# Dummy transposes on TensorE in the waits between the context's last products and the first steps of grouped attention

## The chip, the cores and the metric

The kernel runs on one core of one Trainium2 chip, as one launch. The metric is the device time of that launch in microseconds (us).

## The reference

The whole program is two transformer layers on a 128 x 256 input `x`: grouped attention over a context of 12544 rows, relative self-attention, six local layers, a biased attention over the same context, a gated recurrence and a mixture of experts. The change lies at the seam between the keys and values of the context and the grouped attention of the first layer, so that is what is shown:

```python
q = (x @ Wq.T).reshape(Bx, Sx, NKV, rep, HD)            # 128 rows, 4 groups, 4 heads each, 16 wide
k = (context @ Wk.T).reshape(Bx, Tx, NKV, HD)           # 12544 rows
v = (context @ Wv.T).reshape(Bx, Tx, NKV, HD)
scores = jnp.einsum('bsgrd,btgd->bgrst', q, k) * scale
attn = jax.nn.softmax(scores, axis=-1)
out = jnp.einsum('bgrst,btgd->bsgrd', attn, v)
return out.reshape(Bx, Sx, NH * HD) @ Wo.T
```

Here `x` is the layer-normed input, `context` is `ctx_1024`, and the result is added to `x` ahead of the next part. The biased attention of the second layer uses the same context with its own weights; its keys and values are made in the same pass and parked in HBM.

## The kernel before

The program is a row of stages. Each builds one instruction stream per engine, with semaphores between them, and a barrier of all engines ends it. `context_and_shared_attention` is one such stage, in two halves, with no barrier between them.

**First half: keys and values.** The context comes in 14 chunks of 896 rows. For each chunk, TensorE (PE) makes six key products (line 490) and seven value products (line 499, six matmuls each) into banks 0 to 5 of PSUM, in turn. ScalarE (ACT) copies them out (line 621, and line 628, which counts `v_kept`), and VectorE (DVE) takes the low parts of the keys. Between them PE scores the first two heads against keys that are ready (`first`, line 480, into banks 6 and 7), and DVE keeps the largest score of each piece (line 664, which counts `scan_maxed`). There are `FIRSTS` of these scans, and the last chunk's `LAST_SLOTS` hold the last four.

**Second half: attention.** Heads are worked off in pairs, `SETS` = 8 of them. For a pair, two things are done to all keys:

- a *scan* (`scan`, line 515) multiplies the queries of one head with two pieces of 512 keys, into two banks (0 and 1, or 2 and 3, in turn). DVE takes the row maximum (`top`, line 696). That gives the largest score of a pair of heads before its exponentials begin;
- a *step* (`turned_scores`, line 543, then `weigh`, line 560) makes the scores again, keys on the partitions, with the maximum already taken off. They lie in banks 4 to 6. ACT takes the exponential of two tiles of 512 columns (line 643), and `weigh` multiplies them with the values and sums in bank 7.

While pair h is in its steps, pair h+1 is scanned: the order of PE is written out by hand, one step and about one scan in turn, `STEPS` = 25 steps for a pair. `lower` (line 527) turns the negated maxima into a row for the queries, and DVE adds it to the queries (line 718). `fold` (line 569) sums the four lanes of a pair that is done.

**The seam.** PE's stream after the last chunk is: wait for `v_kept` (all value products copied out), wait for `scan_maxed` (all first scans reduced), then `HEADSTART` = 4 scans. `lower(0)` stands behind the first of them. Scan 1 waits for the reduction of scan 0, scan 2 for DVE's addition to the queries, scan 3 for the reduction of scan 1, and so on: each waits until the bank pair two slots back has been read. Then come `turned_scores(0)` and the loop over the steps; its first round holds two scans (numbers 4 and 5), `turned_scores(1)` and `weigh(0)`; its second, scan 6, `turned_scores(2)` and `weigh(1)`. `turned_scores(0)` waits for DVE's addition; `weigh(0)` for two exponentials.

On GpSimd (POOL) the seam has a copy of the last values, two copies of values into place (line 438) and a fill of the next group's keys (line 440). On the SP queue the loads of the next group's keys (line 410) are paced by the count of scans: the r-th of six waits for 1 + 3r scans.

A transpose of 128 x 128 on PE, as in `Norm.turn` (line 185), is a matmul with the identity matrix `c.ident`. The local transformer has a helper `stay_awake` (line 1222) which issues n of them, of `c.ident` itself, into a bank that nobody reads.

Of the kernel before, what the change touches and what calls it, by code (L numbers as in the profile page):

```python
# [12 lines left out]
P = 128  # L13
# [209 lines left out]
def context_and_shared_attention(nc, c):  # L223
# [23 lines left out]
    def lowered_after(i):  # L247
        return i // AU if i % AU == 0 else SETS - 1 if i == SCANS - 1 else None
# [17 lines left out]
    with ExitStack() as ctx:  # L266
# [39 lines left out]
        def blocks(m):  # L306
            return range(2 * m, min(2 * m + 2, NB))
# [16 lines left out]
        scanned, scan_maxed = c.sem("first_scanned"), c.sem("first_scan_maxed")  # L324
# [7 lines left out]
        FIRSTS = len(SLOTS) * pairs  # L332
# [113 lines left out]
        def _(pe):  # L446
# [58 lines left out]
            def scan(i):  # L505
                h, ch, r, at, wide = UNITS[i]
                g, head = h * SET // GRP, h * SET % GRP + r
                n = slot["scan", i]
                if i % AU == 0 and h * SET % GRP == 0:
                    pe.wait_ge(keys_in[g % 2], 96 * (g // 2 if g % 2 == 0 else g // 2 + 1))  # L510
                if n >= 2:
                    pe.wait_ge(a_maxed, n - 1)
                for side in range(2):
                    lo = SIDE * side
                    mm = pe.matmul(pair[n % 2][:, side, 0:wide], c.qa[lo:lo + ROWS, g, head * S:(head + 1) * S],  # L515
                                   gkeys[g % 2][lo:lo + ROWS, at:at + wide], start=True, stop=True)
                mm.then_inc(a_made, 1)
                if lowered_after(i) is not None:
                    lower(lowered_after(i))

            def lower(h):
                n = slot["lower", h]
                pe.wait_ge(neg_ready, h + 1)
                if n >= 2:
                    pe.wait_ge(a_maxed, n - 1)
                for r in range(SET):
                    mm = pe.matmul(pair[n % 2][0:QR, 0, r * S:(r + 1) * S], c.gqa_neg[:, h * SET % GRP + r, :], c.ident[:, :], start=True, stop=True)
                mm.then_inc(m_made, 1)

            def turned_scores(t):  # L530
                h, m = divmod(t, STEPS)
                g = h * SET // GRP
                if m == 0:
                    pe.wait_ge(a_maxed, slot["lower", h] + 1)
                for side in range(2):
                    n = SINGLES * h + 2 * m + side
                    if n >= TURNED:
                        pe.wait_ge(exped, n - TURNED + 1)
                for b in blocks(m):
                    for side in range(2):  # L540
                        n = SINGLES * h + 2 * m + side
                        lo = SIDE * side
                        mm = pe.matmul(c.bank(4 + n % TURNED)[:, (b % 2) * SETW:(b % 2 + 1) * SETW],  # L543
                                       gkeys[g % 2][lo:lo + ROWS + 1, b * P:(b + 1) * P], qb[h % 2][lo:lo + ROWS + 1, :], start=True, stop=True)
                        if b == blocks(m)[-1]:
                            mm.then_inc(b_made, 1)
# [17 lines left out]
            def fold(h):  # L564
# [4 lines left out]
                    mm = pe.matmul(pair[n % 2][:, 0, r * VM:(r + 1) * VM], kept[h % 2][:, r * S:(r + 1) * S], c.lane_fold[:, :], start=True, stop=True)  # L569
                mm.then_inc(fold_made, 1)  # L570

            pe.wait_ge(v_kept, BLK * n_chunks)
            pe.wait_ge(scan_maxed, FIRSTS)
            for i in range(HEADSTART):
                scan(i)
            turned_scores(0)
            for t in range(SETS * STEPS):
                if folded_at(t) is not None:
# [9 lines left out]
        def _(act):  # L588
# [21 lines left out]
            for ch, i, par in chunks():  # L610
                if ch + 1 < n_chunks:
                    split(ch + 1)
                if ch + 1 == n_chunks:
                    act.wait_ge(ctx_low, n_chunks)
                    act.activation(probT[0][:, 0, 0:1], c.eps[:, 0:1], ACT.Exp)
                if i > 0:
                    act.wait_ge(k1_stored[par], 16 * SPLIT * i)
                    act.wait_ge(k2_stored[par], 16 * SPLIT * 2 * KT * i)
                for u, (m, _, r, n) in enumerate(k_units):
                    act.wait_ge(k_made, KU * ch + u + 1)  # L620
                    act.copy(keys[par][0:m, 0, r, n * HC:(n + 1) * HC], unit_bank(ch, u)[0:m, 0:HC]).then_inc(k_high, 1)  # L621
                for b in range(BLK):
                    act.wait_ge(v_made, BLK * ch + b + 1)
                    if b == 0 and par == 0 and i > 0:
                        act.wait_ge(v_stored, 16 * i)
                    if b == 0 and i > 0:
                        act.wait_ge(v1_kept, ch - 1)
                    act.copy(vals[:, :, par * BLK + b, :], unit_bank(ch, KU + b)[:, 0:W].rearrange("p (h d) -> p h d", d=HD)).then_inc(v_kept, 1)  # L628
# [20 lines left out]
        def _(dve):  # L649
# [26 lines left out]
            for ch, i, par in chunks():  # L676
                if ch + 1 < n_chunks:
                    split(ch + 1)
                if i > 0:
                    dve.wait_ge(k1_stored[par], 16 * SPLIT * i)  # L680
                    dve.wait_ge(k2_stored[par], 16 * SPLIT * 2 * KT * i)
                for u, (m, _, r, n) in enumerate(k_units):
                    cols = slice(n * HC, (n + 1) * HC)
                    dve.wait_ge(k_high, KU * ch + u + 1)
                    dve.tensor_tensor(keys[par][0:m, 1, r, cols], unit_bank(ch, u)[0:m, 0:HC], keys[par][0:m, 0, r, cols].bitcast(F32),  # L685
                                      ALU.subtract).then_inc(k_low, 1)
                    for s in scans_after_keys(ch, u):
                        first(*s)
                for b in range(BLK):
                    for s in scans_in(i, par, b):  # L690
                        first(*s)

            def top(i):
                h, ch, r, _, wide = UNITS[i]
                dve.wait_ge(a_made, i + 1)
                dve.tensor_reduce(chunk_max[h % 2][:, r, ch:ch + 1], pair[slot["scan", i] % 2][:, :, 0:wide], AX_XY, ALU.max).then_inc(a_maxed, 1)  # L696
                if i % AU == AU - 1:
                    negate(h, slot["scan", i])
                if lowered_after(i) is not None:
                    lower(lowered_after(i))  # L700
# [1729 lines left out]
```

## Time and profile before

| | us |
|---|---|
| median of 3 runs | 1404.29 |
| lowest and highest run | 1402.70, 1418.48 |
| the profiled execution, its own time | 1405.84 |
| its span, first to last instruction | 1404.1 |
| granted clock of TensorE, mean of the span | 0.957 |

The rows are of the profiled execution. Time lies on the axis of its span, which begins at its first instruction; 1.7 us of its own time lie around the span. The granted clock is a share of TensorE's full speed: 1.00 is 2.4 GHz and 0.50 is 1.2 GHz. PE stands for TensorE's matmuls, PEld for its weight loads. A group's time in a timeline runs from the first start to the last end, and a matmul's end is modelled: one matmul takes longer than the distance to the next. The idle time in brackets is that of the engine just before the group, with what ended it.

### The profile page before, as it was taken

To read this page: it belongs to the slowest core of one execution; us is meant where nothing else is said; L and a number is where in the kernel's file an instruction comes from. 1 tells how busy PE (TensorE), PEld (TensorE's weight loads), DVE (VectorE), ACT (ScalarE), POOL (GpSimd) and SP (SyncE) were. 2 spreads that over 40 slices of the span, in tenths; PEclk is the share of its full clock that TensorE was granted. 3 is DMA by queue.
4 is the path that set the end of the run, shared out by engine and by line. 5 is a ranking of instruction groups with operands and counts; after the bars stand their busy time and mean duration, and the time that the engine had idled before them with its cause. 6 is when DMAs were issued, how large, how long until landed. Compare 5 with 4: busy or idle time off the path is not lost. (4 is left out here: it accounts for less than half of the span.)

```text
span 1404.1 us, 30932 instructions
## 1 busy us (share of the span) xinstructions
PE 1279.8 (91%) x12015; PEld 924.0 (66%) x12015; DVE 923.8 (66%) x1890; ACT 849.7 (61%) x1543; POOL 106.6 (8%) x168
## 2 busy tenths in 40 slices
PE   5999998999999976999898986899999999997588
PEld 5988885555555434656765764577777777775488
DVE  6355545899999514654665464899999999972510
ACT  4555553787888861443543451588888888885232
POOL 3000002000000001110111011000000000000100
PEclk9999998999999987999999997799999999998889
DMA  3998985513150016452344207799999999938140
GB/s 120 296 297 291 299 275 174 70 17 54 25 110 2 2 41 268 198 180 90 119 149 167 102 0 314 262 360 367 351 374 348 366 366 355 377 108 309 80 150 35
DMA packets 84897, 276.25 MB, mean 197 GB/s; under 512 B 10077, under 2 KB 53473, under 8 KB 78465
## 3 DMA queue, kind: packets, MB, share of 16 engines
q1 hardware_dynamic: 84768, 274.48, 56.4%
q8 instruction: 88, 1.44, 0.4%
q14 instruction: 41, 0.33, 0.1%
HBM read 229.36 MB, written 45.09 MB: 195 GB/s over the span
## 5 line engine op out<-in xcount | busy, mean ns | idle before, releaser
L643 ACT ACTIVATE ctx_tiles_then_probT<-banks 128x512 f32<-128x512 f32 (+1 forms) x400 | 213.7, 586 | 60.4 <-PE banks L543 60.0
L2219 ACT ACTIVATE biased_scores<-biased_scores,biased_neg_max 128x896 f32<-128x896 f32 x224 | 234.6, 1048 | 20.6 <-DVE biased_neg_max L2256 20.6
L2250 DVE CUSTOM_DVE_ANT_0 biased_scores<-banks,biased_scores 128x896 f32<-128x896 f32 x224 | 243.4, 1089 | 0.0
L2172 PE MATMUL banks<-ident,biased_scores 128*128 128x128 f32 x1568 | 221.2, 281 | 3.6 <-ACT biased_probT L2226 3.5
L696 DVE TENSOR_REDUCE gqa_chunk_max<-banks 128x1 f32<-128x1024 f32 (+1 forms) x182 | 209.4, 1162 | 22.3 <-PE banks L515 17.8
L2172 PEld LDWEIGHTS banks<-ident,biased_scores 128*128 128x128 f32 x1568 | 169.7, 142 | 57.3 <-issue 57.3
L2226 ACT COPY biased_probT<-banks 128x512 f32<-128x512 f32 x224 | 131.2, 586 | 53.4 <-PE banks L2172 51.2
L2263 DVE COPY biased_probT<-banks 128x384 f32<-128x384 f32 x224 | 124.4, 555 | 32.8 <-PE banks L2172 29.2
L2186 PE MATMUL banks<-biased_probT,biased_wq_then_v 128*32 128x128 f32 x3136 | 119.6, 276 | 0.7 <-DVE biased_probT L2263 0.7
L490 PE MATMUL banks<-ctx_parts_then_keys,kv_parts_then_qb 128*128 128x448 f32 (+1 forms) x504 | 107.2, 370 | 0.0
L2186 PEld LDWEIGHTS banks<-biased_probT,biased_wq_then_v 128*32 128x32 f32 x3136 | 89.5, 109 | 19.6 <-issue 18.6
L490 PEld LDWEIGHTS banks<-ctx_parts_then_keys,kv_parts_then_qb 128*128 128x128 f32 (+1 forms) x504 | 85.9, 172 | 17.7 <-issue 1.9
L499 PE MATMUL banks<-kv_parts_then_qb,ctx_parts_then_keys 128*128 128x320 f32 x588 | 93.9, 313 | 1.8 <-DVE keys_out L685 1.8
L499 PEld LDWEIGHTS banks<-kv_parts_then_qb,ctx_parts_then_keys 128*128 128x128 f32 x588 | 87.4, 188 | 6.8 <-issue 4.0
L2157 PE MATMUL banks<-biased_keys,biased_q_high 32*128 32x448 f32 x448 | 65.0, 487 | 12.9 <-DVE biased_unit_max L2250 10.6
L628 ACT COPY _then_weights_then_v_raw<-banks 128x320 f32<-128x320 f32 x98 | 41.6, 426 | 58.0 <-PE banks L499 56.5
L621 ACT CAST keys_out<-banks 128x448 fp32r<-128x448 f32 (+1 forms) x84 | 44.3, 530 | 47.5 <-PE banks L490 47.4
L560 PE MATMUL banks<-ctx_tiles_then_probT,gqa_wq_then_v 128*32 128x256 f32 x784 | 66.0, 403 | 0.0
L685 DVE TENSOR_TENSOR keys_out<-banks,keys_out 128x448 fp32r<-128x448 f32 (+1 forms) x84 | 48.8, 614 | 26.0 <-ACT keys_out L621 26.0
L1241 PE MATMUL banks<-loc_wqkv,loc_tT 128*128 128x512 f32 x144 | 65.1, 610 | 0.0
L560 PE MATMUL banks<-ctx_tiles_then_probT,ts_and_q_then_v_and_kept 128*32 128x256 f32 x784 | 63.8, 391 | 0.3 <-ACT ts_and_q_then_v_and_kept L634 0.2
L659 DVE TENSOR_TENSOR ctx_parts_then_keys<-ctx_tiles_then_probT,ctx_parts_then_keys 128x1792 fp32r<-128x1792 f32 x14 | 28.3, 2025 | 50.8 <-ACT ctx_parts_then_keys L604 50.8
(354 smaller groups left out, 1826.7 us busy)
## 6 DMA issues: line engine op xcount, KB each, us to landing
biased_scores<-in_bias SPq DMA_DIRECT2D x112, 896.0 KB, 7.1
keys_scratch<-keys_out SPq DMA_DIRECT2D x140, 224.0 KB, 3.4
biased_keys<-keys_scratch SPq DMA_DIRECT2D x16, 1568.0 KB, 10.3
loc_wqkv<-in_loc_Wqkv SPq DMA_DIRECT2D x6, 3072.0 KB, 10.0
biased_scores<-in_moe_W SPq DMA_DIRECT2D x13, 1024.0 KB, 6.8
ctx_tiles_then_probT<-in_ctxT SPq DMA_DIRECT2D x14, 896.0 KB, 6.3
values_scratch<-_then_weights_then_v_raw SPq DMA_DIRECT2D x7, 1792.0 KB, 7.4
_then_weights_then_v_raw<-values_scratch SPq DMA_DIRECT2D x16, 784.0 KB, 9.8
```

What stands on the lines that cost most here:

```text
L490: mm = pe.matmul(unit_bank(ch, u)[0:m, 0:HC], wk_part[:, a, k, w0:w0 + m], ctx_part[par][:, b, k, n * HC:(n + 1) * HC], start=(t == 0), st ...
L499: mm = pe.matmul(unit_bank(ch, KU + b)[:, 0:W], ctx_part[par][:, x, k, b * P:(b + 1) * P], wv_part[:, w, k, :], start=(t == 0), stop=(t == ...
L560: mm = pe.matmul(acc[VW * lane:VW * (lane + 1), :], gv[g % 2][:, side * NB + b, :], probT[n % PT][:, b % 2, :], start=(b < 2), stop=(b >= ...
L643: act.activation(probT[n % PT].rearrange("p b s -> p (b s)")[:, 0:wide], c.bank(4 + n % TURNED)[:, 0:wide], ACT.Exp).then_inc(exped, 1)
L696: dve.tensor_reduce(chunk_max[h % 2][:, r, ch:ch + 1], pair[slot["scan", i] % 2][:, :, 0:wide], AX_XY, ALU.max).then_inc(a_maxed, 1)
L1241: mm = pe.matmul(c.bank(b), tT[:, k, :], wqkv[:, k, u * 512:(u + 1) * 512], start=(k == 0), stop=(k == KT - 1))
L2172: mm = pe.transpose(turn_bank[u][:, (b - b0) * S:(b - b0 + 1) * S], region(e)[:, b * P:(b + 1) * P], c.ident[:, :])
L2186: mm = pe.matmul(acc[h % 2][VW * lane:VW * (lane + 1), 0:S], v[h % 2][:, k, :], probT[(e + j // BLK) % RING][:, j % BLK, :], start=(k < 4) ...
L2219: act.activation(region(e), region(e), ACT.Exp, bias=neg_max[h % 2][:, 0:1]).then_inc(exped, 1)
L2226: act.copy(probT[e % RING][:, b0:b1, :].rearrange("p b s -> p (b s)"), turn_bank[u][:, 0:(b1 - b0) * S]).then_inc(prob_kept[u], 1)
L2250: dve.tensor_tensor_reduce(part, c.ps[:, first:first + 2, 0:HALF_RUN], part, 1.0, LOWEST, ALU.add, ALU.max, unit_max[h % 2][:, n:n + 1]).t ...
L2263: dve.tensor_copy(probT[e % RING][:, b0:b1, :].rearrange("p b s -> p (b s)"), turn_bank[u][:, 0:(b1 - b0) * S]).then_inc(prob_kept[u], 1)
```

## The change

A helper `stay_awake(n)` is added to the stage. It issues n transposes of the identity matrix into columns 0 to 127 of bank 7. It is called in five places, with 17 transposes in all: five behind the wait for `scan_maxed`, which now comes ahead of the wait for `v_kept`; six behind scan 0 (and `lower(0)`); and three behind each of scans 1, 2 and 3, the last three being ahead of `turned_scores(0)`. They carry no semaphore. Nothing is removed.

```diff
--- before.py
+++ after.py
@@ -569,10 +569,17 @@
                     mm = pe.matmul(pair[n % 2][:, 0, r * VM:(r + 1) * VM], kept[h % 2][:, r * S:(r + 1) * S], c.lane_fold[:, :], start=True, stop=True)
                 mm.then_inc(fold_made, 1)
 
+            def stay_awake(n):
+
+                for _ in range(n):
+                    pe.transpose(c.bank(7)[:, 0:P], c.ident[:, :], c.ident[:, :])
+
+            pe.wait_ge(scan_maxed, FIRSTS)
+            stay_awake(5)
             pe.wait_ge(v_kept, BLK * n_chunks)
-            pe.wait_ge(scan_maxed, FIRSTS)
             for i in range(HEADSTART):
                 scan(i)
+                stay_awake(6 if i == 0 else 3)
             turned_scores(0)
             for t in range(SETS * STEPS):
                 if folded_at(t) is not None:
```

## Rows read from the trace of the kernel before

**Rows 1.** The page: busy time, and the clock in 40 slices of 35.1 us

```profile
PE 1279.8 (91%) x12015; PEld 924.0 (66%) x12015; DVE 923.8 (66%) x1890; ACT 849.7 (61%) x1543; POOL 106.6 (8%) x168
...
PEclk9999998999999987999999997799999999998889
```

**Rows 2.** Stretches: us, then busy us and (instructions) per engine, clock, DMA

```profile
235.50:238.90 3.40, 2.00 (x11) 1.05 (x10) 2.30 (x5) 0.43 (x1) 2.75 (x3) 1.00 0.59 204
238.90:252.60 13.70, 12.55 (x78) 6.27 (x78) 10.10 (x9) 6.15 (x12) 6.01 (x2) 0.50 0.88 171
252.60:280.00 27.40, 27.29 (x294) 14.54 (x294) 24.35 (x25) 21.96 (x43) 0.00 (x0) 1.00 0.37 46
```

**Rows 3.** Timeline of PE: start us, us, operation, [idle before <- releaser]

```profile
233.53 2.03 PE L499 MATMUL banks<-kv_parts_then_qb,ctx_parts_then_keys 128*128 128x320 f32 x12
236.08 0.49 PE L515 MATMUL banks<-gqa_keys,gqa_qa 48*128 48x512 f32 x2 [0.52 <-ACT _then_weights_then_v_raw L628]
236.50 0.69 PE L527 MATMUL banks<-ident,gqa_neg 128*113 128x128 f32 x4
237.89 0.82 PE L515 MATMUL banks<-gqa_keys,gqa_qa 48*128 48x512 f32 x4 [0.70 <-DVE gqa_chunk_max L696]
239.71 0.80 PE L515 MATMUL banks<-gqa_keys,gqa_qa 48*128 48x512 f32 x2 [0.99 <-DVE gqa_chunk_max L696]
240.30 0.63 PE L543 MATMUL banks<-kv_parts_then_qb,gqa_keys 49*128 49x256 f32 x4
240.84 0.79 PE L515 MATMUL banks<-gqa_keys,gqa_qa 48*128 48x512 f32 x2
241.97 0.80 PE L515 MATMUL banks<-gqa_keys,gqa_qa 48*128 48x512 f32 x2 [0.34 <-DVE gqa_chunk_max L696]
...
253.93 0.51 PE L515 MATMUL banks<-gqa_keys,gqa_qa 48*128 48x512 f32 x2
...
265.28 0.50 PE L515 MATMUL banks<-gqa_keys,gqa_qa 48*128 48x512 f32 x2
```

**Rows 4.** Timeline of DVE, the same stretch

```profile
233.65 1.09 DVE L664 TENSOR_REDUCE gqa_chunk_max<-banks 128x1 f32<-128x896 f32 x1 [0.57 <-PE banks L480]
...
236.61 1.22 DVE L696 TENSOR_REDUCE gqa_chunk_max<-banks 128x1 f32<-128x1024 f32 x1 [0.74 <-PE banks L515]
237.76 0.41 DVE L718 TENSOR_TENSOR kv_parts_then_qb<-banks,gqa_qa 113x256 fp32r<-113x256 f32 x1
238.43 5.75 DVE L696 TENSOR_REDUCE gqa_chunk_max<-banks 128x1 f32<-128x1024 f32 x5 [0.26 <-PE banks L515]
244.97 1.23 DVE L696 TENSOR_REDUCE gqa_chunk_max<-banks 128x1 f32<-128x1024 f32 x1 [0.79 <-PE banks L515]
```

**Rows 5.** Timeline of ACT, the same stretch

```profile
235.60 0.43 ACT L628 COPY _then_weights_then_v_raw<-banks 128x320 f32<-128x320 f32 x1 [0.45 <-PE banks L499]
240.97 1.08 ACT L643 ACTIVATE ctx_tiles_then_probT<-banks 128x512 f32<-128x512 f32 x2 [4.94 <-PE banks L543]
```

**Rows 6.** Timeline of PE, dummy transposes of the local transformer

```profile
582.12 2.07 PE L1222 MATMUL banks<-ident 128*128 128x128 f32 x17
...
584.28 0.49 PE L1222 MATMUL banks<-ident 128*128 128x128 f32 x3
```

**Rows 7.** Stretch of transposes alone, columns as in rows 2

```profile
582.80:590.10 7.30, 7.30 (x62) 6.63 (x60) 6.06 (x27) 5.75 (x27) 0.00 (x0) 1.00 0.00 0
```

**Rows 8.** Timeline of PE, transposes at half clock

```profile
1324.06 0.63 PE L1600 MATMUL banks<-ident,rec_wk 128*128 128x128 f32 x2
1324.49 1.06 PE L1611 MATMUL banks<-_then_weights_then_v_raw 128*128 128x128 f32 x4
```

**Rows 9.** Timelines of SP and PE, keys of the next group

```profile
244.93 14.89 SPq L410 DMA_DIRECT2D ctx_parts_then_keys<-keys_scratch  x6
...
272.81 0.49 PE L515 MATMUL banks<-ctx_parts_then_keys,gqa_qa 48*128 48x512 f32 x2
```

**Rows 10.** Timeline of PE, the first products of the next stage

```profile
523.78 6.33 PE L921 MATMUL banks<-x_normedT,_then_weights_then_v_raw 128*128 128x128 f32 x32 [0.59 <-DVE x_normedT L191]
```

## The prediction

> **What bounds the kernel now.** I read the page first: PE is busy for 91% of the span, far ahead of DVE (66%) and ACT (61%), and the granted clock is full but for a few slices [rows 1]. The change touches one place only, so the rest of the reading is of that place. The table of stretches gives the clock: it is 1.00 up to about 238.90 and 0.50 (1.2 GHz) from there to 252.60, that is for 13.7 us, in which PE is busy for 12.55; behind it the clock is full again [rows 2]. In the 3.4 us ahead of the fall PE is busy for 2.00 only. The timeline of PE shows why: waits of 0.52, 0.70 and 0.99 us stand ahead of scans 0, 1 and 3 [rows 3]. The first is for ACT's last copy, which ends at 235.60 + 0.43 = 236.03 [rows 5]; the others are for DVE's reductions [rows 4].
>
> What does the half clock cost? From 253.93 to 265.28 PE begins nine scans, one per step, so a step at full clock takes 11.35 / 9 = 1.26 us, with no idle time of PE between. The six from 241.97 (scan 5) to 253.93 (scan 11) take 11.96, where 6 x 1.26 = 7.57 would do [rows 3]. DVE shows the same from its side: its five reductions from 238.43 are back to back, 1.15 us each, and then it waits (0.79 ahead of the next) [rows 4]. So up to about 243 DVE sets the pace, and from there PE does, at half clock.
>
> **The change, term by term.**
>
> *The price of a dummy.* The same instruction stands in the local transformer: 3 in 0.49 us, of which the last one's latency is 0.27, so 0.11 us each [rows 6]. At half clock two transposes of the same shape are followed after 0.43, so 0.215 each [rows 8].
>
> *Five behind the last product.* PE's last product starts near 235.25 (twelve in 2.03 us, one per 0.15, ending at 235.56) and has streamed at 235.40. The reduction they wait for ended at 233.65 + 1.09 = 234.74 [rows 4], so that wait holds nothing. 5 x 0.11 = 0.55 brings PE to 235.95; scan 0 waits for ACT until 236.08. Hidden by 0.13 us. If the cover fails, scan 0 is at most 0.1 late, and the whole chain behind it too.
>
> *Six behind scan 0 and `lower(0)`.* The four matmuls of `lower` start at 236.50 and end at 237.19, the last of them has streamed near 237.03. 6 x 0.11 = 0.66 gives 237.69; scan 1 waits for DVE until 237.89 [rows 3]. Hidden by 0.2.
>
> *Three behind scan 1.* Scan 1 starts at 237.89, and the next scan follows it after some 0.33 (four matmuls in 0.82, one's latency 0.49). Dummies until about 238.55, scan 2 then, and its product is there at 239.05. DVE is busy with scan 1 until 238.43 + 1.15 = 239.58. Hidden by 0.5. The three behind scan 2 end near 239.2, ahead of the release at 239.71: hidden.
>
> *Three behind scan 3.* These stand ahead of `turned_scores(0)`. Scan 3 goes at 239.71 as before (DVE releases it), takes 0.33 where it took 0.59 at half clock, and the dummies 0.33: `turned_scores(0)` starts at 240.37 against 240.30, but needs about 0.33 in place of 0.54. So scan 4 is free to go at 240.70, ahead of the 240.84 that it has now. ACT's first exponential is not later than its 240.97 [rows 5]. Cost nothing; what it would cost at half clock is a rival below.
>
> *The clock.* With 17 dummies, the waits of 0.52 and 0.70 are filled, and of the 0.99 ahead of scan 3 about 0.6. What is still open is about 0.5 ahead of scan 3 and, at full clock, about 0.7 ahead of scan 5, which DVE holds until 241.97. I take it that the clock now stays full. What speaks for it is that transposes alone hold it elsewhere: over 582.80 to 590.10 PE does 62 matmuls, nearly all of them dummies and other transposes, and the clock stays at 1.00 [rows 7].
>
> The Trainium skill says otherwise ("TensorE: Matmul & The Clock Gate", Part 4: PE-mode transpose): a transpose does not count as PE being busy in the way a matmul does, so the full clock does not engage. The trace of the local transformer speaks against it, at 1.00 for 7.3 us [rows 7]. By the trace the sum below holds; by the page the clock falls as it does now, which is the first rival.
>
> *The gain.* Scan 5 stays at 241.97, set by DVE. From there steps take 1.26: scan 6 at 243.23. Scan 6 also needs scan 4's reduction, over at 238.43 + 4 x 1.15 = 243.03, so PE isn't held. Scan 11 stands at 241.97 + 7.57 = 249.54 instead of 253.93: 4.4 us. DVE can follow, its reductions need 1.15 to 1.22 against 1.26. This gain lies on PE's chain, and nothing behind absorbs it: the next group's keys are the only transfer that must come in time. Their six issues end at 259.82 now, and they are used at 272.81 [rows 9]. The last waits for the 16th scan, so it moves forward by the same 4.4, and the use too. The margin stays 13 us, less landing. The first ones wait for POOL's fill, which ends at 244.9 whatever PE does; they come due together, and have 23 us left.
>
> *Sum.* 0 for the dummies, -4.4 for the clock: the profiled execution of 1405.84 (span 1404.1 and 1.7 around it) would take 1401.4. The median of the runs is 1404.29, 1.55 below it; the same step from there gives 1399.9, and I say 1400.0. Bounds: the gain is at most 4.4 and the 0.34 that PE still waits ahead of scan 5 [rows 3], and it is nothing, or a small loss, if the clock falls all the same.
>
> **The rivals.**
>
> *The clock falls anyway, and the dummies run at half speed (the other side).* The place is the three dummies between scan 3 and `turned_scores(0)`. If the clock is at 0.50 from 238.90 as now, they take 3 x 0.215 = 0.65 and go ahead of `turned_scores(0)` at 240.30 and scan 4 at 240.84. Scan 4's reduction then starts 0.45 late (241.49 + 0.80 against 241.84), while scan 5 loses only 0.06, because DVE held it. If the fall comes ahead of the six, they take 1.29 against a hole of 0.86, another 0.43. So +0.1 to +1.1, and I take +0.6: 1404.9. It decides as soon as the clock is below full at scan 4. For it: the openings that are left, and that the clock here fell although no wait had been longer than 0.70. Against it: rows 7. The page's rule on transposes gives just this time.
>
> *The clock falls later, or for a shorter while.* The dummies carry it past scan 3, and it falls in the openings ahead of scans 4 and 5, which hold no dummy. Then fewer of the six slow steps are saved, each worth (11.96 - 7.57) / 6 = 0.73. With two saved, the gain is 1.5: 1402.8. For it: the opening of 0.7 ahead of scan 5. Against it: what precedes the fall now is PE at 2.00 of 3.40 us busy [rows 2], and the new order adds 1.5 us of dummies to just that stretch.
>
> *The work behind meets the clock otherwise.* The clock's changes are not tied to an instruction: at 252.6 it rose in the middle of a group, and at 238.90 it fell amid scans. Moving the later stages by 4.4 us can put more or less of them at half clock. The nearest case: the 32 matmuls at 523.78, 6.33 us, now nearly all at half clock, would take about 3.2 at full [rows 10]. So 3 us either way on top of the gain: 1397 or 1403. For it: the slices with a lower clock from 491 to 562 and from 842 to 913 [rows 1]. Against it: such places gain as often as they lose.
>
> **How the numbers follow.** The forecast (clock full, 1398.5 to 1401.5) has 0.70. The clock falls anyway: 0.10. It falls later: 0.08. The later work meets it otherwise: 0.12, half of it on each side. The range is 1396.5 to 1405.0: it takes in 1397, 1403 and most of the first rival. What a measurement of this kernel can tell from no change is about 2%, 28 us; all cases lie within 9 us of 1404.29. So within 2% has 0.98, and either side 0.01.
>
> **What would show it.** In the profile of the changed kernel: a group of 17 transposes of the identity in this stage; granted clock 1.00 from 222 to 280, and a mean of 0.962 instead of 0.957 (13.7 us at half are 0.005 of the span); scan 0 still at about 236.1, scan 5 at 242.0, scans 1.26 apart from there; DVE's waits of 0.8 to 0.9 between 244 and 253 gone. The end of the stage, and each stage behind it, comes 4.4 earlier. I am wrong if the clock still falls between 236 and 252, if scan 0 or scan 1 comes over 0.2 later than now, or if the stage's gain is there and the end of the span does not show it.

## The result, and the profile after

The changed kernel takes 1403.6 us in the median of 20 runs (1398.7 to 1416.4), the kernel before 1408.2 in the median of 20 (1402.7 to 1424.7). The ratio of their runs is 0.9945, 95% interval 0.9922 to 0.9969, so about 8 us faster on the mean and 4.6 on the median, well within 2%. A ratio leaves out the slow runs, those over 1.5% above the fastest of their kernel; medians, means and counts here take in all runs. The forecast was 1400.0 in a range of 1396.5 to 1405.0. The kernel before was shown with three runs only; twenty put its median at 1408.2 instead of 1404.3.

The profiled execution after takes 1405.11 us (span 1403.4), hardly less than the 1405.84 of before. The page, the same lines as [rows 1]:

```profile
PE 1281.0 (91%) x12035; PEld 926.7 (66%) x12035; DVE 923.6 (66%) x1890; ACT 850.2 (61%) x1543; POOL 106.8 (8%) x168
...
PEclk9999999999999986999999997799999999998889
```

PE has 20 matmuls more: 5 + 6 + 3 x 3 is 20, and the 17 of the text ahead of the result is a slip in adding up (each place was reckoned with its own number, so none of the times depends on it). The table of stretches, columns as in [rows 2]:

```profile
33.10:36.50 3.40, 3.40 (x15) 3.40 (x15) 2.33 (x5) 0.85 (x2) 0.46 (x2) 0.53 0.57 122
...
220.80:227.70 6.90, 6.90 (x19) 4.49 (x20) 2.93 (x4) 1.07 (x2) 0.00 (x0) 0.52 0.39 95
...
235.50:238.90 3.40, 3.20 (x19) 2.24 (x18) 2.26 (x3) 0.85 (x2) 0.00 (x0) 1.00 0.89 295
238.90:252.60 13.70, 13.03 (x117) 8.07 (x115) 11.83 (x14) 6.52 (x13) 8.77 (x4) 1.00 0.63 171
252.60:280.00 27.40, 27.28 (x298) 14.43 (x290) 24.89 (x25) 22.42 (x43) 0.00 (x0) 1.00 0.59 72
```

From 238.90 to 252.60 the granted clock is 1.00, where it was 0.50. But this execution lost time ahead of the seam, at half clock near 33 and from 220.8 to 227.7. The timeline of PE (as [rows 3]):

```profile
238.11 2.03 PE L499 MATMUL banks<-kv_parts_then_qb,ctx_parts_then_keys 128*128 128x320 f32 x12
239.98 0.71 PE L575 MATMUL banks<-ident 128*128 128x128 f32 x5
240.65 0.50 PE L515 MATMUL banks<-gqa_keys,gqa_qa 48*128 48x512 f32 x2
241.08 0.69 PE L527 MATMUL banks<-ident,gqa_neg 128*113 128x128 f32 x4
241.61 0.82 PE L575 MATMUL banks<-ident 128*128 128x128 f32 x6
242.47 0.49 PE L515 MATMUL banks<-gqa_keys,gqa_qa 48*128 48x512 f32 x2
242.90 0.55 PE L575 MATMUL banks<-ident 128*128 128x128 f32 x3
243.38 0.49 PE L515 MATMUL banks<-gqa_keys,gqa_qa 48*128 48x512 f32 x2
...
244.72 0.55 PE L575 MATMUL banks<-ident 128*128 128x128 f32 x3
245.20 0.50 PE L543 MATMUL banks<-kv_parts_then_qb,gqa_keys 49*128 49x256 f32 x4
245.53 0.39 PE L515 MATMUL banks<-gqa_keys,gqa_qa 48*128 48x512 f32 x2
246.55 0.50 PE L515 MATMUL banks<-gqa_keys,gqa_qa 48*128 48x512 f32 x2 [0.62 <-DVE gqa_chunk_max L703]
...
247.78 0.51 PE L515 MATMUL banks<-gqa_keys,gqa_qa 48*128 48x512 f32 x2
```

and that of DVE, whose waits of [rows 4] behind the fifth reduction are gone (twelve stand in a row now):

```profile
243.01 14.11 DVE L703 TENSOR_REDUCE gqa_chunk_max<-banks 128x1 f32<-128x1024 f32 x12 [0.26 <-PE banks L515]
```

The seam starts 4.6 us later here than in before and gives back 4.5, which is why the two profiled spans are nearly the same. To compare executions, starts have to be taken from the last value product (its last matmul of line 499). For this and all later traces, in us (the last column goes to the start of the last matmul of the last fold; in e4, e11 and e12 scan 30 and the last fold also hold a pause of TensorE that is told of in the last section):

```
                     last     from there to                              to the
                     product  scan 0   4      5      6     11     30     last fold
before               235.25    0.82  5.59   6.72   8.88  18.68  43.32   278.1
e1_before_again      235.53    0.82  5.60   6.73   8.89  19.69  46.13   280.9
e2_order_only        239.00    0.91  5.68   6.81   8.97  17.94  42.53   277.3
e8_before_last_pair  237.96    0.82  5.59   6.72   8.88  19.69  55.91   296.8
after                239.83    0.83  5.71   6.72   7.96  14.28  38.88   273.6
e6_after_again       238.00    0.83  5.72   6.73   7.98  14.28  38.88   273.6
e13_after_control    237.39    0.83  5.72   6.73   7.96  14.27  38.87   273.7
e3_first_eleven      235.02    0.83  5.60   6.73   8.68  18.56  43.19   278.0
e4_last_nine         234.59    0.91  5.79   6.81   8.04  14.35  40.39   289.8
e9_doubled           235.21    1.33  7.73   7.97   9.73  16.00  40.61   275.4
e7_after_last_pair   238.16    0.83  5.73   6.74   7.99  14.30  38.90   279.8
e10_pair_change      235.75    0.83  5.71   6.73   7.97  14.28  39.50   277.3
e11_keys_wait        233.85    0.82  5.70   6.72   7.95  14.28  40.66   275.4
e12_both             236.35    0.82  5.72   6.73   7.96  14.27  43.14   281.0
```

### The profile page after: what moved, and what is told of

It reads as the page before. It is cut to its first block and busy times, and to the rows that moved or that the text cites. A ratio compares the mean times of both kernels' runs of the same rounds, so it can differ in the third digit from the quotient of the medians.

```text
span 1403.4 us, 30971 instructions
## 1 busy us (share of the span) xinstructions
PE 1281.0 (91%) x12035; PEld 926.7 (66%) x12035; DVE 923.6 (66%) x1890; ACT 850.2 (61%) x1543; POOL 106.8 (8%) x168
## 5 line engine op out<-in xcount | busy, mean ns | idle before, releaser
L628 ACT CAST keys_out<-banks 128x448 fp32r<-128x448 f32 (+1 forms) x84 | 44.4, 531 | 48.9 <-PE banks L490 48.8
## 6 DMA issues: line engine op xcount, KB each, us to landing
loc_wqkv<-in_loc_Wqkv SPq DMA_DIRECT2D x6, 3072.0 KB, 10.2
```

## The experiments

Theory A: the gain is the full clock in the steps behind the seam. B: it comes from the new order of the two waits. C: the dummies cost time where they stand. D, formed after the result: the dummies also make the long runs rarer; the expectations of e6 and e8 put the long runs down to the last pair of heads at half clock. I call a run long when it is above 1412 us. Each kernel was run 12 times, with 35 runs of before per chip between them; a ratio is that to before on the same chip.

**e1_before_again**: no edit.

> The kernel before, unchanged, run as if it were a change. Theory A (the clock falls at the seam and the slow steps are what the dummies save): no difference to before, ratio within 0.997 to 1.003, and its profile shows the clock at 0.50 again somewhere in the first steps of grouped attention, though the stretch may be shorter or longer than the 13.7 us of the first profile; that length is what spreads the runs of before from 1402 to 1425 us. Theory B (the clock has nothing to do with the spread): the stretch is 13.7 us again while the time is another.

Measured: 1414.9 us, ratio 0.9992 (0.9956 to 1.0027). The clock falls at the same point and stays down for 20.4 us instead of 13.7:

```profile
235.60:239.00 3.40, 2.19 (x12) 1.05 (x10) 2.10 (x5) 0.43 (x1) 2.57 (x3) 1.00 0.53 184
239.00:259.40 20.40, 19.08 (x122) 9.33 (x120) 13.99 (x12) 9.45 (x18) 6.19 (x2) 0.50 0.91 153
```

So the stretch has no fixed length, as A has it. It does not set a run's time by itself: this execution took 1405.99 us, as the first one did, because the stages behind the last fold gave back what the seam lost (887.8 us here, 890.7 there). The same kernel now spreads from 1402.4 to 1431.0 us, and the mean clock falls with the time, from 0.959 to 0.930.

**e2_order_only**:

```diff
-            stay_awake(5)
...
-                stay_awake(6 if i == 0 else 3)
```

> The two waits of TensorE at the seam stand in the new order, and there is no dummy. Theory A: same as before, 0 us, and the clock falls in the first steps as in before. Theory B (the order of the waits gives the gain, since scan_maxed is consumed early): about 4 us faster than before, clock unchanged.

Measured: 1407.3 us, ratio 0.996 (0.9922 to 0.9999). By time alone B isn't ruled out. The trace rules it out for the 4.4 us: scans 0 to 6 start where they do in before or 0.09 later, and the clock is low for 10.2 us again:

```profile
243.80:254.00 10.20, 9.52 (x64) 4.63 (x62) 7.54 (x7) 4.80 (x9) 4.85 (x1) 0.51 0.80 150
```

The fastest run, 1402.9, is no faster than the 1402.8 of before. Whether the order has a part in the long runs stays open: 4 of 12 runs are long here, 24 of 35 of before on this chip.

**e3_first_eleven** and **e4_last_nine**, each with one part of the dummies:

```diff
-                stay_awake(6 if i == 0 else 3)
+                stay_awake(6 if i == 0 else 0)
```

```diff
-            stay_awake(5)
...
-                stay_awake(6 if i == 0 else 3)
+                stay_awake(0 if i == 0 else 3)
```

> The five and the six dummies only, the nine behind scans 1 to 3 left out. Theory A: these fill the waits of 0.5 and 0.7 us and leave some 1.0 and 0.9 us open ahead of scan 3 and scan 5. If they alone hold the clock, 4 to 5 us faster than before; if the nine are needed, the clock falls in some executions and the gain is 0 to 3 us on the median. I expect 2 to 4 us. Theory C (the nine are dead weight on the path ahead of the first step): this one is faster than the full change by up to 0.3 us.

> The nine dummies behind scans 1 to 3 only, the first eleven left out. Theory A: the waits of 0.5 and 0.7 us stay open, the later ones are partly filled; the clock falls in about half of the executions, 0 to 3 us faster than before on the median. Theory C: if the clock falls, the last three run at half speed ahead of the first step, and it is 0.1 to 1 us slower than before.

Measured: the eleven alone give nothing, 1416.1 us, ratio 0.9992 (0.9949 to 1.0035), a miss of my 2 to 4 us. They only put the fall off: it comes at 242.0, behind the openings ahead of scans 3 to 5. This is the prediction's second rival, come true where the last nine are missing. The stretches:

```profile
235.00:242.00 7.00, 4.93 (x34) 3.23 (x34) 5.61 (x8) 1.51 (x3) 6.08 (x4) 1.00 0.77 258
242.00:252.20 10.20, 10.20 (x70) 4.69 (x68) 6.81 (x6) 5.10 (x10) 2.67 (x1) 0.50 0.94 124
```

The last nine alone give 1412.0 us, ratio 0.9962 (0.9925 to 0.9999), and two of the twelve runs are at 1401, where the fastest of all runs of before is 1402.3. Six of the twelve are long. In its profile the clock holds through the seam, scan 11 at 14.35. So this one execution did without the first eleven; whether all do wasn't traced. But the clock falls at the last change of pairs, and stays down for the whole last pair:

```profile
440.00:472.40 32.40, 31.11 (x332) 16.82 (x332) 29.54 (x30) 25.35 (x49) 0.00 (x0) 1.00 0.01 2
472.40:512.00 39.60, 39.60 (x274) 16.26 (x270) 0.58 (x3) 24.22 (x46) 0.00 (x0) 0.50 0.00 1
```

Its timeline of PE has a step (lines 543 and 560) every 1.73 us there:

```profile
489.89 0.79 PE L543 MATMUL banks<-kv_parts_then_qb,ctx_parts_then_keys 49*128 49x256 f32 x4
490.62 1.08 PE L560 MATMUL banks<-ctx_tiles_then_probT,ts_and_q_then_v_and_kept 128*32 128x256 f32 x8
491.62 0.79 PE L543 MATMUL banks<-kv_parts_then_qb,ctx_parts_then_keys 49*128 49x256 f32 x4
```

At full clock such a step takes 1.25, set by ACT, so this costs 25 x 0.48 = 12 us. It is a second place where the clock can fall, and what the next kernels were built for. PE waits 0.82 us there for DVE (`lower`); the profile of after has the same wait of 0.8, and there the clock stays full, so what sets the fall off isn't shown.

**e6_after_again** and **e13_after_control**: the changed kernel, no edit, on two more chips.

> The changed kernel again, beside runs of before on the same chip. Theory A (the full clock through the first steps, 4.4 us): the fastest runs of the two differ by 4 us (1398.7 against 1402.7), and the median by 4 to 5 us, 1404 to 1412 according to how often the last pair of heads runs at half clock. Theory D (the dummies at the seam also change how often the last pair of heads is slow): the share of runs above 1412 us is clearly smaller than in before, and the median differs by 7 us or more.

> The changed kernel as it is, as the control of the three others on the same chip: fastest run 1398.5, median 1400 to 1404, 0 to 2 of 12 runs above 1412.

Measured: 1400.9 and 1402.4 us, ratios 0.9926 (0.9890 to 0.9963) and 0.9952 (0.9911 to 0.9994). The fastest runs are 1398.6 and 1399.9, against 1402.6 and 1402.3 of before beside them: 4.1 and 2.4 us, where A had 4. The medians are 14.5 and 10.8 us apart, more than the 4 to 5 of A alone. Of all 44 runs of the changed kernel 3 are above 1412 us, of 137 of the kernel before 80. So both signs of D are there, fewer long runs and a median over 7 us lower; they don't tell where the long runs are made.

**e7_after_last_pair** and **e8_before_last_pair**: three dummies in each of the last 25 steps, once on the changed kernel, once on the kernel before.

```diff
+                if t >= (SETS - 1) * STEPS:
+                    for _ in range(3):
+                        pe.transpose(c.bank(1)[:, 0:P], c.ident[:, :], c.ident[:, :])
                 weigh(t)
```

> The changed kernel and three more dummies in each of the last 25 steps, where no scans are left, ahead of the weighing. Theory A with the second place (the clock can fall at the change of pairs near 472 us and then doesn't rise again for the whole last pair, 25 steps of 1.73 in place of 1.25 us, 12 us): no run above 1410 us, median 1399 to 1403, so 10 to 13 us faster than before on this chip. Its rival (the dummies take time that ACT's pace doesn't hide): each step 0.1 to 0.3 us longer, 3 to 8 us lost, median above 1404 with no tail.

> The kernel before with the three dummies in each of the last 25 steps, and none at the seam. The difference between this and e7_after_last_pair is the seam alone, with the other place held in both. Theory A: this one is 4 to 5 us slower than e7_after_last_pair, 1403 to 1407, without runs above 1412. Theory D: it is slower by 4.4 and its tail is gone too, since the tail is made in the last pair and not at the seam; if runs above 1412 remain here and not in e7, the seam makes them.

Measured: 1407.6 and 1416.1 us. e7's rival came true: its last fold starts 6.2 us later than in after, 0.25 for each step, the cost of the dummies, and its fastest run is 1405.8. Three of its runs are above 1410, where A had none. The pair tells what the seam is worth with the last pair held in both: 8.5 us on the median, not the 4 to 5 expected. Of e8's runs nine are above 1412 (up to 1426), of e7's one (1412.9); with 6.2 us taken off for the dummies in the last pair, which both have, it is five against none. So D as it was expected, with the long runs made in the last pair, is wrong: the seam itself makes long runs, and e8's trace, which is of its longest run, shows how. The table of stretches has the half clock for 44.4 us, and the timeline of PE still has 2.16 us from scan to scan 30 us behind the fall:

```profile
235.50:240.80 5.30, 4.00 (x24) 2.81 (x22) 3.14 (x6) 1.28 (x3) 1.95 (x2) 1.00 0.44 150
240.80:285.20 44.40, 43.13 (x278) 20.81 (x276) 27.45 (x24) 21.00 (x39) 6.82 (x3) 0.51 0.52 88
```

```profile
270.60 0.79 PE L515 MATMUL banks<-gqa_keys,gqa_qa 48*128 48x512 f32 x2
271.20 0.63 PE L543 MATMUL banks<-kv_parts_then_qb,gqa_keys 49*128 49x256 f32 x4
271.75 1.08 PE L560 MATMUL banks<-ctx_tiles_then_probT,gqa_wq_then_v 128*32 128x256 f32 x8
272.76 0.79 PE L515 MATMUL banks<-gqa_keys,gqa_qa 48*128 48x512 f32 x2
```

Scan 30 comes at 55.91 there and at 38.90 in e7: 17.0 us, nearly all of the 17.95 between the two profiled runs.

**e9_doubled**: `stay_awake(10)`, `stay_awake(12 if i == 0 else 6)`.

> The change with twice as many dummies in each of its five places: 10, 12, 6, 6 and 6. By the prices of the prediction (0.11 us each, holes of 0.68, 0.86, 1.2, 0.7 and 0.3) the ten delay scan 0 by 0.5 us, the twelve scan 1 by another 0.5, and the last six the first step by 0.3 to 0.6, partly hidden: 1.2 to 1.6 us slower than the full change at the end of the seam, which the trace must show. If it is no slower there, the terms that I put at nothing have more room than I said; if the change itself had already cost something, this one costs the full 20 x 0.11 = 2.2 us.

Measured: 1405.1 us. Scan 0 is 0.50 later than in after, scan 11 and the last fold are 1.7 later, just above the 1.2 to 1.6 expected and below the 2.2 of dummies that cost their full time. So C is true of dummies beyond the waits, and the twenty fill most of what the waits hold. Four of the twelve runs are above 1412, though the clock of its trace is full from the seam to the last fold; why wasn't found.

**e10_pair_change**, **e11_keys_wait** and **e12_both** were tries for a better kernel: dummies at the changes of pairs, dummies in the wait for key pieces ahead of the seam, and both.

```diff
-                pe.wait_ge(neg_ready, h + 1)
                 if n >= 2:
                     pe.wait_ge(a_maxed, n - 1)
+                    for _ in range(6):
+                        pe.transpose(pair[n % 2][:, 1, 0:P], c.ident[:, :], c.ident[:, :])
+                pe.wait_ge(neg_ready, h + 1)
```

```diff
+                if n == len(SLOTS) * (pairs - 2):
+                    pe.wait_ge(scan_maxed, n)
+                    for _ in range(24):
+                        pe.transpose(c.bank(7)[:, 0:P], c.ident[:, :], c.ident[:, :])
                 if n % len(SLOTS) == 0:
                     pe.wait_ge(c.gqa_pieces_in[i % 2], 96 * (i // 2 + 1))
```

> The changed kernel and six dummies at each of the seven changes of pairs, in the 0.8 us in which TensorE waits for the negated maxima ahead of `lower`. Theory A with a second place (what makes the runs above 1412 us that the changed kernel still has is a fall of the clock at the last change of pairs): no run above 1410 us, fastest run 1398.5 as before, since the wait hides the dummies; a run's time is then set by what happens ahead of the seam alone. Its rival (the dummies there are late on the path, 7 x 0.1 to 0.3 us): fastest run 1399.5 to 1401.

> The changed kernel and 24 dummies (2.6 us) in the wait of 3.4 us for the first group's key pieces, in the last chunk ahead of the seam. Theory A: the clock no longer falls there (3.4 to 6.8 us at half clock in every profile so far), the last value product starts 1.5 to 3.5 us earlier, and the median is 1.5 to 3 us below that of the changed kernel on the same chip. Rival (the transfer ends the wait and PE catches up anyway, or the dummies keep PE from keys that came early): same as the changed kernel, or up to 1 us slower.

> Both of these additions to the changed kernel. Theory A: the fastest run 1396 to 1397.5, median 1396 to 1400, and nothing above 1410; it is the fastest of all kernels of this study.

Measured: 1405.2, 1407.5 and 1407.8 us, beside 1402.4 of e13 on the same chip. None beats the changed kernel's median, and all three expectations failed: e11 was to gain 1.5 to 3 us and is 5.1 slower, e12 was to be the fastest of all. e10's rival was right in kind, but its fastest run of 1402.6 is beyond the 1401 that it gave. e10 loses 3.7 us up to the last fold: only the last of the seven changes has an open wait of 0.8, at the six others the dummies push the work back by 0.6 each. None of its runs is above 1412, but 3 of 44 is too rare to be shown gone by 12 runs, and e12, with the same dummies, has three of twelve above 1412 again. So nothing shows that the changes of pairs make the long runs that are left. In e11's trace the last product starts at 233.85, earlier than in any other, and the clock is 1.00 from 200 on:

```profile
200.00:217.00 17.00, 16.65 (x105) 15.11 (x103) 6.28 (x9) 8.13 (x17) 0.56 (x1) 1.00 0.84 249
217.00:236.00 19.00, 18.08 (x97) 13.64 (x98) 12.01 (x15) 5.12 (x11) 1.25 (x2) 1.00 0.49 142
```

That is what the 24 dummies were made for, but it isn't shown to be their doing. Without them the clock falls near 220 in eleven traces and not in e4's, where the last product starts at 234.59; with them it falls in neither of two (e11 and e12). The expectation's "in every profile so far" overlooked e4. The profiled span of e11 is the shortest of all, 1397.3. But five of its twelve runs are above 1412, up to 1431.7; which place made those wasn't profiled and stays open.

## Why the prediction was right

**The place and the mechanism.** Right. In the three profiles of the changed kernel, and in the five of kernels that have its twenty dummies or more, the clock is full for at least 28 us from the last product on. In all four traces without dummies at the seam it fell, e2 with the new order of the waits among them, and in e3, with eleven, it fell later. The first rival is ruled out here, and with it, for this seam, the Trainium skill's rule that the full clock does not engage for transposes ("TensorE: Matmul & The Clock Gate", Part 4: PE-mode transpose): at a granted clock of 1.00 from 238.90 to 252.60 the trace disagrees with it.

**The gain in one execution.** Right: scan 5 was to stay (6.72 from the last product, measured 6.72), scan 6 to come 7.98 behind it (7.96), scan 11 at 14.29 (14.28). The profiled pair gains 4.4 there [rows 3] and 4.5 at the last fold.

**The price of the dummies.** Hidden, as said, but with less room. A group of three takes 0.48 us from its start to the next scan (242.90 to 243.38), not the 0.33 of three times 0.11, and starts 0.43 behind a scan, not 0.33. Counted from the last product, the first step comes 0.32 later than in before, not 0.07, and scan 4 comes 0.12 later instead of 0.14 earlier. DVE's release of scan 5 swallows it.

**The sum.** The term that was mis-sized is the gain of the clock, "4.4 us". It was taken from one execution, in which the clock came back after 13.7 us, as if that were a property of the kernel. Four traces without dummies at the seam have 10.2, 13.7, 20.4 and 44.4 us, and reach scan 30 at 42.5, 43.3, 46.1 and 55.9, against 38.87 or 38.88 in the three of after: gains of 3.7, 4.4, 7.3 and 17.0, 8.1 on the mean. The measured mean gain of 20 runs against 20 is 7.9 (1411.4 against 1403.5). These two agree, but four traces are few, and the largest of the four is of the longest of twelve runs (e8), so part of the agreement may be chance.

**The number.** In part luck. The measured 1403.6 lies in the stated range, but above the 1398.5 to 1401.5 that had a chance of 0.70, at a place that the prediction had for two of its rivals. The start was taken from three runs and was 3.9 us too low. The step of 4.3 from there and the 4.6 between the medians agree, but on the two other chips the same two kernels are 10.8 and 14.5 apart: with 7 of 20, 19 of 35 and 22 of 35 long runs the median of before is 1408.2, 1413.3 and 1415.4, and the prediction had no term for that.

**Later work meets the clock otherwise.** This is no rival but a part of every execution, and work ahead of the seam meets it otherwise too, by more. The last product starts anywhere from 234.6 to 239.8 in kernels that are the same up to there, in step with the time at half clock near 33 and 220 (none in e4, 10.2 us in after); in after it was 4.6 us later than in before. Behind the last fold the time is 887.8 to 891.5 us in all of them.

**The signs.** The clock is full from 227.7 on, not from 222, and its mean is 0.959, not 0.962, since this execution had more of the half clock ahead of the seam; e6 and e13 have 0.963 and 0.962. The end of the stage did not come 4.4 earlier on the axis (the last fold starts at 513.10, in before at 513.04), only counted from the last product.

## What to carry to other kernels

When TensorE's clock falls at a seam, what it costs is how long it stays down behind the seam, and here that went from 10.2 to 44.4 us. Take several profiles before putting a figure on it, and compare stretches from a fixed instruction, not from the start of the span. In these runs dummies paid only inside waits that another engine ends: twenty of them in this seam's waits gave 8 us on the mean, while 36 where PE had no wait cost 3.7, and 75 in steps with little slack cost 6.2.

## What the runs showed that I had not expected

- Steps at half clock can go on at half clock though PE hardly waits. PE is busy for 43.13 of 44.40 us in e8's trace, and 39.60 of 39.60 in e4's, and the granted clock is 0.51 and 0.50 all the while. In e3 it came back after 10.2 us, all of them busy. What ended such a stretch sooner or later isn't shown.
- In three of the fourteen traces (e4, e11 and e12) PE pauses once in this stage for 1.2 to 1.6 us with nothing that ends it, in e11 in the middle of the eight matmuls of one group. In e12 the clock then falls to 0.50 for 3.4 us (264.7 to 268.1). All three have edited code, but so have others without it; the cause was not tested. The lines are e11's:

```profile
258.88 0.63 PE L564 MATMUL banks<-ctx_tiles_then_probT,gqa_wq_then_v 128*32 128x256 f32 x5
260.66 0.62 PE L564 MATMUL banks<-ctx_tiles_then_probT,gqa_wq_then_v 128*32 128x256 f32 x3 [1.15 <-issue]
```
